# Grouped-query attention with a feed-forward branch: three vectors of the first group rotated first, maxima in a row, and no filling passes on TensorE

## The chip, the core and the metric

One NeuronCore of a Trainium2 chip. The time is the device time of one execution in microseconds (us), the median of the runs. The engines are TensorE (PE; its weight loads are PEld), VectorE (DVE), ScalarE (ACT), GpSimd (POOL) and the queue of SyncE (SP), which issues all DMAs here.

## What is computed

A layer with two branches over x of 4 batches, 512 rows, 128 columns. Both read the normalised x; their results are added to x.

```python
xn = _layernorm(x)
# attention: 16 query heads, 4 key/value heads, 64 wide
q = _rms_norm((xn @ Wq.T).reshape(b, l, 16, 64), q_norm_w)
k = _rms_norm((xn @ Wk.T).reshape(b, l, 4, 64), k_norm_w)
v = (xn @ Wv.T).reshape(b, l, 4, 64)
# all rows but the first are rotated
q_img * cos + _rotate_half(q_img) * sin        # the same for k
attn = softmax(q @ k.T)                        # 4 query heads share a key head
out = (attn @ v) @ Wo.T
# feed-forward: 3 blocks of linear (int4 weights + LoRA), layernorm, gelu, linear, + residual
return x + attention(xn) + ffn(xn)
```

## The kernel before

The work is 16 groups: 4 batches (b) by 4 key heads (g), group n = 4 b + g, each with 4 query heads of 512 rows. `attention_ffn` writes the instruction stream of each engine by hand; engines meet only in semaphores. A group goes through these stages:

1. Project: for each of 4 tiles of 128 rows, `project` multiplies x by the group's weights in three passes (high and low parts, for precision) of 384 columns: 4 query vectors of 64 columns, then the key, then the value. ScalarE copies the first 320 into `raw`, the value into `v_one`.
2. Rotate: `rotate` on GpSimd makes `rotated` from `raw` with the tables `cos_w` and `sin_w` and scales it with the root mean square of each vector (`ss`, `sum_eps`, `rms_rs`). The buffers `raw` and `rotated` are two each, used in turn; there is one `crossed`.
3. Turn: TensorE transposes `rotated` in three uses of a scratch bank, ("turn", n, j): j = 0 the key with one query vector, j = 1 and 2 two query vectors each. ScalarE rounds them to the high part (`q_hi`, `k_hi`), VectorE subtracts that for the low part (`q_split`, `k_lo`), and SP copies the high part of two query vectors into `q_split` (`copy_hi`).
4. Maxima: 16 tiles of 128 query rows by 512 keys on TensorE (`max_tile`, `max_tile_hi`, two banks `max_ps`), each reduced on VectorE (`reduce_max`). Tile i is written when the maximum of tile i - 2 is taken. The maxima of 4 or 8 tiles are transposed to a row ("maxrow"), copied by ScalarE and put into `q_hi` by a DMA, so that the scores come out with the maximum subtracted.
5. Scores: 16 slots s (query head s // 4, key tile s % 4). `score_tile` makes two passes, ScalarE takes the exponent, and `pv_tile` multiplies by the values one head later. In each slot TensorE also does pieces of the groups ahead and of the feed-forward.

For group 0 everything is special. x is normalised, its transpose taken, and groups 0 and 1 are projected before any scores. `rotate_0` rotates group 0 on VectorE, tile by tile, all five vectors (4 q, 1 k; `NV` = 5, 320 columns): it sums the squares that ScalarE has made (`early_squares`), multiplies by the tables, adds, and multiplies by GpSimd's power of the sums (`early_rs`). The tables themselves are built from small ones by `build_table(engine, n, c)`: n = 0 the 1024 cells of the four q, n = 1 the 256 of the key, c = 0 cosine, 1 sine. GpSimd builds n = 0, VectorE n = 1. `copy_first` and `place_first` bring the maxima of head 0 and of head 1 into place as soon as 4 tiles of each are reduced; head 0's row is what the first score waits for. `GROUP_0` lists which scratch uses stand in which slot of group 0, `GROUP_0_MAX` which tiles of maxima (group, tile). The two scratch banks are taken alternately in the order of the list `EARLY`; a use waits until the use before it in the same bank has been read.

VectorE's order in group 0 is a plain list at the end of its block: `rotate_0`, four maxima, `split` of turns (0, 1) and (0, 0), two maxima, statistics of the next x, and so on. GpSimd's order is: the q tables, the two powers, `rotate(1)`, `next_xn(1)`, the dequantised feed-forward weights, `rotate(2)`, `rotate(3)`, then the loop over the groups. Group 3's first turn, ("turn", 3, 0), stands in slot 2 of group 1.

`keep_busy(count, ps)` issues passes on TensorE whose result nothing reads: ten after the last projection, two after the transposes, three and six around the first row of maxima.

## Time and profile before

| | us |
|---|---|
| median of 3 runs | 565.36 |
| lowest and highest | 563.04, 568.53 |
| the profiled execution | 563.88 |
| its span | 562.1 |
| TensorE busy in it | 545.5 (97%) |
| VectorE busy | 382.5 (68%) |
| ScalarE busy | 323.5 (58%) |
| GpSimd busy | 284.2 (51%) |

The span is the time from the first to the last instruction on the core; all times of rows are from its start. Rows of a timeline merge neighbouring instructions of one form ("x4"), and neighbours overlap a little, since a duration includes the pipeline's ends. An idle time in brackets is what the engine waited just before, with what ended it. The granted clock of TensorE (PEclk) is a share of 2.4 GHz: 1.00 or, at its lower level of 1.2 GHz, 0.50.

### The profile page before, as it was taken

Reading aid. Unit: us, or ns where it says so; the run is one execution under the profiler, and the core shown is the slowest. Engines: PE = TensorE matmul, PEld = TensorE weight load, DVE = VectorE, ACT = ScalarE, POOL = GpSimd, SP = SyncE. Lnnn points to the kernel's source line nnn. Section 1 sums busy time; section 2 is a strip of 40 time slices with the busy share of each in tenths; the row PEclk is TensorE's granted clock in tenths of the full one; section 3 lists DMA queues with packets and bytes.
Section 4 is the critical chain, followed back from the end, with each engine's and each line's share of the span. In section 5 each row is a group of like instructions: output and inputs, shape, how many; then the busy total and the mean of one; then the engine's idle time right before and its main releaser. Section 6 shows DMA issues by size and latency. Waiting matters only on the chain.

```text
span 562.1 us, 9765 instructions
## 1 busy us (share of the span) xinstructions
PE 545.5 (97%) x3708; PEld 490.1 (87%) x3708; DVE 382.5 (68%) x780; ACT 323.5 (58%) x624; POOL 284.2 (51%) x172
## 2 busy tenths in 40 slices
PE   3799999999999999999999999999999999999998
PEld 2567889898999989899899989999899998889897
DVE  6985897677766776766666677666667766665423
ACT  4657557576575737557554755757465564636341
POOL 4799918648093562918457390845729093000000
PEclk9989999999999999999999999999999999999999
DMA  7021210100010000100001000100001010010000
GB/s 210 19 59 39 57 37 2 21 20 19 20 37 21 3 19 20 39 21 13 17 11 39 20 20 20 20 25 15 20 19 39 20 21 17 3 39 1 21 1 19
DMA packets 11166, 15.25 MB, mean 27 GB/s; under 512 B 1424, under 2 KB 8368, under 8 KB 11120
## 3 DMA queue, kind: packets, MB, share of 16 engines
q1 hardware_dynamic: 11120, 14.63, 11.3%
q8 instruction: 30, 0.49, 0.4%
q14 instruction: 16, 0.13, 0.1%
HBM read 5.05 MB, written 1.05 MB: 11 GB/s over the span
## 4 chain that ended last, share of the span: by engine, by line
PE 93%; DVE 3%; ACT 2%; issue 1%; DMA 0%; POOL 0%; DVEq 0%; POOLq 0%
PE pv_ps L782 37%; PE score_ps L768 11%; PE score_ps L769 10%; PE max_ps L723 10%; PE scratch_ps L696 8%; PE scratch_ps L702 2%; PE scratch_ps L899 2%; PE scratch_ps L910 2%; PE scratch_ps L704 2%; PE scratch_ps L703 2%; PE scratch_ps L803 1%; PE scratch_ps L804 1%; PE scratch_ps L805 1%; PE max_ps L731 1%; PE score_ps L811 1%
## 5 line engine op out<-in xcount | busy, mean ns | idle before, releaser
L782 PEld LDWEIGHTS pv_ps<-v_one,probs 128*128 128x128 f32 x2016 | 264.0, 191 | 22.2 <-issue 1.3
L782 PE MATMUL pv_ps<-v_one,probs 128*128 128x65 f32 x2016 | 252.5, 268 | 0.0
L1021 DVE TENSOR_REDUCE neg_max<-max_ps 128x1 f32<-128x512 f32 x256 | 173.1, 685 | 70.6 <-PE max_ps L723 64.8
L558 ACT ACTIVATE probs<-score_ps 128x512 f32<-128x512 f32 x256 | 152.3, 595 | 118.8 <-PE score_ps L769 114.9
L768 PE MATMUL score_ps<-q_split,k_hi 128*128 128x512 f32 x256 | 121.0, 472 | 0.0
L769 PE MATMUL score_ps<-q_hi,k_lo 65*128 65x512 f32 x256 | 101.3, 396 | 0.0
L723 PE MATMUL max_ps<-k_hi,q_split 128*128 128x512 f32 x237 | 94.4, 401 | 0.9 <-DVE neg_max L1021 0.8
L463 POOL TENSOR_TENSOR rotated<-raw 128x1280 f32<-128x1280 f32 x12 | 28.3, 2361 | 108.5 <-ACT v_one L524 108.5
L1014 DVE TENSOR_TENSOR q_split<-scratch_ps,q_hi 64x512 fp32r<-64x512 f32 x62 | 42.7, 689 | 19.8 <-ACT q_hi L538 19.3
L723 PEld LDWEIGHTS max_ps<-k_hi,q_split 128*128 128x128 f32 x237 | 44.7, 190 | 12.1 <-DVE neg_max L1021 2.3
L471 POOL TENSOR_TENSOR rms_rs<-sum_eps,minus_half 128x20 f32<-128x20 f32 x15 | 53.2, 3544 | 1.2
L768 PEld LDWEIGHTS score_ps<-q_split,k_hi 128*128 128x128 f32 x256 | 48.8, 191 | 4.9 <-issue 3.9
L527 ACT ACTIVATE raw<-scratch_ps 128x320 f32<-128x320 f32 x64 | 27.9, 436 | 42.7 <-PE scratch_ps L704 42.7
L769 PEld LDWEIGHTS score_ps<-q_hi,k_lo 65*128 65x128 f32 x256 | 49.0, 191 | 3.7 <-issue 2.9
L465 POOL TENSOR_TENSOR crossed<-raw,sin_w 128x640 f32<-128x640 f32 x30 | 46.2, 1562 | 1.5 <-DVE rotated L1102 1.5
L538 ACT ACTIVATE q_hi<-scratch_ps 64x512 fp32r<-64x512 f32 x60 | 35.6, 593 | 14.9 <-PE scratch_ps L696 12.5
L469 POOL TENSOR_TENSOR rotated<-raw,cos_w 128x1280 f32<-128x1280 f32 x15 | 43.8, 2920 | 0.0
L472 POOL TENSOR_TENSOR rotated<-rotated,crossed 128x1280 f32<-128x1280 f32 x15 | 43.7, 2913 | 0.0
L481 POOL TENSOR_TENSOR f_var<-f_mv,ln_eps 128x4 f32<-128x4 f32 x12 | 2.4, 203 | 78.2 <-DVE f_mv L1181 78.2
L475 POOL TENSOR_TENSOR rotated<-rotated,rms_rs 128x1280 f32<-128x1280 f32 x15 | 35.0, 2334 | 1.2
L1046 DVE TENSOR_TENSOR o_lo<-scratch_ps,o_hi 128x512 fp32r<-128x512 f32 x31 | 21.3, 688 | 17.8 <-ACT o_hi L542 17.8
L696 PE MATMUL scratch_ps<-ident,rotated 128*128 128x128 f32 x188 | 28.4, 274 | 2.5 <-DVE rotated L1102 1.3
(136 smaller groups left out, 667.6 us busy)
## 6 DMA issues: line engine op xcount, KB each, us to landing
q_split<-q_hi SPq DMA_DIRECT2D x32, 256.0 KB, 3.0
out_tok<-x SPq DMA_DIRECT2D x5, 256.0 KB, 3.3
out<-out_tok SPq DMA_DIRECT2D x3, 256.0 KB, 3.6
xn_t<-w_proj SPq DMA_DIRECT2D x1, 576.0 KB, 5.9
h<-x SPq DMA_DIRECT2D x2, 256.0 KB, 3.2
o_tok<-wo SPq DMA_DIRECT2D x1, 512.0 KB, 3.4
q_hi<-max_row SPq DMA_DIRECT2D x31, 4.0 KB
o_tok<-qweights SPq DMA_DIRECT2D x1, 384.0 KB, 5.3
```

Source lines behind the costliest of these rows:

```text
L465: nc.gpsimd.tensor_tensor(halves(crossed[:])[:, :, :, s, :], halves(r[:])[:, :, :, 1 - s, :], halves(sin_w[:])[:, :, :, s, :], ALU.mult).t ...
L469: nc.gpsimd.tensor_tensor(dst[:], r[:], cos_w[:], ALU.mult).then_inc(pool_step, 1)
L471: nc.gpsimd.tensor_tensor(rms_rs[:], sum_eps[:], minus_half[:], ALU.pow).then_inc(pool_step, 1)
L472: nc.gpsimd.tensor_tensor(dst[:], dst[:], crossed[:], ALU.add).then_inc(pool_step, 1)
L558: nc.scalar.activation(probs[s // NT % 2][:, s % NT, :], score_ps[s % 2][:], ACT.Exp).then_inc(exp_done, 1)
L696: last = nc.tensor.transpose(ps[:, c * P:(c + 1) * P], tiles(c), ident[:])
L723: nc.tensor.matmul(max_ps[s % 2][:], q_split[slot][:, s // NT, (s % NT) * P:(s % NT + 1) * P], k_hi[slot][:], start=True, stop=True).then_ ...
L768: nc.tensor.matmul(score_ps[s % 2][:], k_hi[g][:, keys], q_split[g][:, hd, :], start=True, stop=False)
L769: nc.tensor.matmul(score_ps[s % 2][:], k_lo[g][0:65, keys], q_hi[g][0:65, hd, :], start=False, stop=True).then_inc(score_full, 1)
L782: last = nc.tensor.matmul(pv_ps[hd % 2][:, c * 65:(c + 1) * 65], probs[hd % 2][:, kc, c * P:(c + 1) * P], v_one[slot][:, kc, :], start=(kc ...
L1014: last = nc.vector.tensor_tensor(q_split[slot][64:128, head, :], ps[64 * k:64 * k + 64, :], q_hi[slot][0:64, head, :].bitcast(F32), ALU.su ...
L1021: nc.vector.tensor_reduce(neg_max[slot][:, s:s + 1], max_ps[s % 2][:], AX.X, ALU.max, negate=True).then_inc(max_done, 1)
```

## The change

- The query columns of a projection are stored in another order: vectors 2 and 3 first, then 0 and 1, then the key. `rotate_0` on VectorE takes only the last 192 columns (`FIRST`: q0, q1, k; `NF` = 3). The first 128 (`SECOND`: q2, q3) are rotated by GpSimd behind it, in five multiplications and additions and one power; their sum of squares is made by VectorE after `rotate_0`, between two weight splits.
- VectorE builds all four tables. GpSimd builds none.
- Projections (2, 0) and (2, 1) are issued before the first scores, in the two score banks, between the first maxima. The other projections move one slot ahead, and the turns of group 1 one or two slots back: (1, 0), (1, 1), (1, 2) in slots 7, 8, 9. `xn_turn` and the first part of the LoRA product share slot 10.
- VectorE takes maxima 6 to 11 in a row. The split of q2 and q3 and the statistics of the next x stand behind them, ahead of maxima 12 to 15. The last two steps of rotation 1 (an addition and a multiplication of 1280 columns) move from GpSimd to VectorE, behind maximum 15; GpSimd waits for them before rotation 2, since `crossed` is one buffer.
- `rotate(1)` on GpSimd starts behind the pair's work.
- ScalarE rounds the first turns before it squares group 1, and the second pair after the two projections. On SP, head 0's row is placed before the copy of the second pair. Head 1's row is transposed in slot 2, not 1.
- The 21 passes of `keep_busy` are gone.

```diff
-MAX_HI = 3
+MAX_HI = 4
-GROUP_0 = {0: [("proj", 2, 1)], 1: [("proj", 2, 2)], 2: [("proj", 2, 3)], 3: [("proj", 3, 0)], 4: [("proj", 3, 1)],
-           5: [("proj", 3, 2)], 6: [("maxrow", 0, 1), ("turn", 1, 0)], 7: [("proj", 3, 3), ("turn", 1, 1)],
-           8: [("turn", 1, 2)], 9: [("xn_turn", 1)], 10: [("lora", 0)], 11: [("lora", 1)], 13: [("turn", 2, 0)],
+GROUP_0 = {0: [("proj", 2, 2)], 1: [("proj", 2, 3)], 2: [("proj", 3, 0)], 3: [("proj", 3, 1)], 4: [("proj", 3, 2)],
+           5: [("proj", 3, 3)], 6: [("maxrow", 0, 1)], 7: [("turn", 1, 0)], 8: [("turn", 1, 1)],
+           9: [("turn", 1, 2)], 10: [("xn_turn", 1), ("lora", 0)], 11: [("lora", 1)], 13: [("turn", 2, 0)],
...
@@ SP
             copy_hi(0, 0)
+            place_first(0, max_first[:])
             copy_hi(0, 1)
-            place_first(0, max_first[:])
...
@@ GpSimd
-            pool.wait_ge(tab_in, 16 * 2)
-            pool.wait_ge(xn_tok_ready, 1)
-            for c in range(2):
-                build_table(nc.gpsimd, 0, c)
...
+            pool.wait_ge(rotated_ready, 1)
+            pair = rotated[0][:, :, SECOND]
+            nc.gpsimd.tensor_tensor(pair, raw[0][:, :, SECOND], cos_w[:, :, SECOND], ALU.mult).then_inc(early_pair_step, 1)
+            for s in range(2):
+                nc.gpsimd.tensor_tensor(halves(crossed[:])[:, :, 0:2, s, :], halves(raw[0][:])[:, :, 0:2, 1 - s, :],
+                                        halves(sin_w[:])[:, :, 0:2, s, :], ALU.mult).then_inc(early_pair_step, 1)
+            pool.wait_ge(early_pair_step, 3)
+            nc.gpsimd.tensor_tensor(pair, pair, crossed[:, :, SECOND], ALU.add).then_inc(early_pair_step, 1)
+            early_power(2, second_cells, early_pair_step)
...
+            nc.gpsimd.tensor_tensor(pair4, pair4, pair_rs.unsqueeze(3).to_broadcast([P, NT, 2, DH]),
+                                    ALU.mult).then_inc(early_pair_ready, 1)
...
+                if m == 1:
+                    return
                 nc.gpsimd.tensor_tensor(dst[:], dst[:], crossed[:], ALU.add).then_inc(pool_step, 1)
...
+            pool.wait_ge(pool_step, 6)
+            pool.wait_ge(rotated_ready, 2)
             rotate(2, last_two(2), 0, squares_done=True)
...
@@ ScalarE
+            first_hi()
             act.wait_ge(early_half_turned, NT)
             square(1, [early["proj", 1, t] for t in (NT - 2, NT - 1)], 1)
-            act.wait_ge(dve_step, NT)
-            copy_raw(early["proj", 2, 0], 2, 0)
-            first_hi()
+            first_proj(0)
             copy_first(0, max_first[:])
+            first_proj(1)
+            second_hi()
...
@@ TensorE
-            pe.wait_ge(w_lo_ready, 3)
-            project(early["proj", 2, 0], 2, 0)
-            keep_busy(10, score_ps[0][:])
             for j in (1, 0):
                 turn_heads(early["turn", 0, j], 0, 0, j)
-            for t in range(NT):
-                last = nc.tensor.transpose(pv_ps[1][:, t * P:(t + 1) * P], rotated[0][:, t, P:2 * P], ident[:])
-            last.then_inc(early_turn_full, 1)
-            keep_busy(2, score_ps[0][:])
-            for s in range(NT):
-                first_max_tile(s)
-            keep_busy(3, score_ps[0][:])
+            pe.wait_ge(w_lo_ready, 3)
+            project_to(score_ps[0], 2, 0).then_inc(early_proj_full, 1)
+            first_max_tile(0)
+            first_max_tile(1)
+            project_to(score_ps[1], 2, 1).then_inc(early_proj_full, 1)
+            first_max_tile(2)
+            first_max_tile(3)
             first_max_row(0)
             first_max_tile(4)
             first_max_tile(5)
-            keep_busy(6, score_ps[1][:])
+            pe.wait_ge(early_pair_ready, 1)
+            for t in range(NT):
+                last = nc.tensor.transpose(pv_ps[1][:, t * P:(t + 1) * P], rotated[0][:, t, SECOND], ident[:])
+            last.then_inc(early_turn_full, 1)
...
@@ VectorE
             split_w(0)
+            dve.wait_ge(tab_in, 16 * 2)
+            build_table(nc.vector, 0, 0)
+            build_table(nc.vector, 1, 0)
             split_xn(0, full(dve, early["xn_turn", 0])[:])
-            dve.wait_ge(tab_in, 16 * 2)
-            for c in range(2):
-                build_table(nc.vector, 1, c)
+            build_table(nc.vector, 0, 1)
+            build_table(nc.vector, 1, 1)
             split_w(1)
-            split_w(2)
             rotate_0()
...
+            dve.wait_ge(pool_step, 5)
+            nc.vector.tensor_tensor(rotated[1][:], rotated[1][:], crossed[:], ALU.add).then_inc(pool_step, 1)
+            dve.wait_ge(pool_step, 6)
+            d3 = rotated[1][:].rearrange("p t (j d) -> p (t j) d", d=DH)
+            nc.vector.tensor_tensor(d3, d3, rms_rs[:].unsqueeze(2).to_broadcast([P, NT * NV, DH]),
+                                    ALU.mult).then_inc(rotated_ready, 1)
...
-        "w_proj": t(np.concatenate([w_q, w_k, w_v], 2)),
+        "w_proj": t(np.concatenate([w_q[:, :, P:], w_q[:, :, :P], w_k, w_v], 2)),
```

In VectorE's row from the end of the first rotation (the multiplication by `early_rs`) to the first splits of group 1 (`k_lo`), before:

```order
L1102 TENSOR_TENSOR rotated<-rotated,early_rs 128x640 x2
L1001 TENSOR_REDUCE ss<-rotated 128x20
L1036 TENSOR_TENSOR w_lo<-xn_t,w_hi 128x384
L1021 TENSOR_REDUCE neg_max<-max_ps 128x1 x4
...
L1021 TENSOR_REDUCE neg_max<-max_ps 128x1 x2
L983 BN_STATS ln_stats<-h 128x6 x4
L989 BN_AGGR ln_mv<-ln_stats 128x2 x4
L1021 TENSOR_REDUCE neg_max<-max_ps 128x1 x2
L1133 TENSOR_TENSOR q_split<-pv_ps,q_hi 64x512 x2
L1021 TENSOR_REDUCE neg_max<-max_ps 128x1 x4
L1001 TENSOR_REDUCE ss<-rotated 128x20
L1021 TENSOR_REDUCE neg_max<-max_ps 128x1 x4
L1009 TENSOR_TENSOR k_lo<-scratch_ps,k_hi 64x512
```

and now, from maxima 4 and 5 on:

```order
L1055 TENSOR_REDUCE neg_max<-max_ps 128x1 x2
L1035 TENSOR_REDUCE ss<-rotated 128x20
L1055 TENSOR_REDUCE neg_max<-max_ps 128x1 x6
L1173 TENSOR_TENSOR q_split<-pv_ps,q_hi 64x512 x2
L1017 BN_STATS ln_stats<-h 128x6 x4
L1023 BN_AGGR ln_mv<-ln_stats 128x2 x4
L1035 TENSOR_REDUCE ss<-rotated 128x20
L1055 TENSOR_REDUCE neg_max<-max_ps 128x1 x4
L1182 TENSOR_TENSOR rotated<-rotated,crossed 128x1280
L1185 TENSOR_TENSOR rotated<-rotated,rms_rs 128x1280
L1043 TENSOR_TENSOR k_lo<-scratch_ps,k_hi 64x512
```

The statistics and the q split moved behind maximum 11, and two operations of 1280 columns came in behind maximum 15.

GpSimd's row from the first layernorm's power (`ln_rs`) to the start of rotation 2 (the second `crossed`), now, with what each waits for:

```order
L447 TENSOR_TENSOR ln_rs<-ln_var,minus_half 128x4 [waits ln_varred]
L454 TENSOR_TENSOR early_rs<-early_sum_eps,minus_half 128x6 [waits early_half] x2
L464 TENSOR_TENSOR rotated<-raw,cos_w 128x4x128 [waits scratch_free0,rotated_ready,scratch_free1,tables_set]
L466 TENSOR_TENSOR crossed<-raw,sin_w 128x4x2x32 x2
L469 TENSOR_TENSOR rotated<-rotated,crossed 128x4x128 [waits early_pair_step]
L454 TENSOR_TENSOR early_rs<-early_sum_eps,minus_half 128x8 [waits early_half]
L474 TENSOR_TENSOR rotated<-rotated,early_rs 128x4x128 [waits early_pair_step]
...
L525 TENSOR_TENSOR o_tok<-o_tok,h 128x768 [waits deq]
L486 TENSOR_TENSOR crossed<-raw,sin_w 128x20x32 [waits scratch_free1,scratch_free0,rotated_ready,pool_step]
```

Two tables of 1024 cells left it, six operations of the pair came in, and its second rotation starts with a wait for VectorE.

## Rows read from the trace of the kernel before

**Rows 1.** Page, part 4: the chain that ended last, by engine.

```profile
PE 93%; DVE 3%; ACT 2%; issue 1%; DMA 0%; POOL 0%; DVEq 0%; POOLq 0%
```

**Rows 2.** By stretches: busy per engine (PE, PEld, DVE, ACT, POOL), PEclk, DMA.

```profile
25.70:29.10 3.40, 2.80 (x9) 1.45 (x10) 3.30 (x6) 1.60 (x4) 3.32 (x4) 1.00 0.65 134
29.10:32.50 3.40, 3.40 (x9) 2.65 (x9) 3.30 (x12) 0.00 (x0) 3.40 (x1) 0.50 0.11 24
...
45.00:50.00 5.00, 4.47 (x34) 3.87 (x32) 1.00 (x2) 4.36 (x11) 4.92 (x2) 1.00 0.00 1
62.00:74.60 12.60, 11.93 (x88) 10.74 (x87) 10.63 (x20) 8.21 (x15) 9.29 (x4) 1.00 0.33 83
```

**Rows 3.** Timeline of TensorE: start, duration, instruction, count, idle before.

```profile
28.88 2.77 PE L811 MATMUL score_ps<-xn_hi,w_hi 128*128 128x512 f32 x6
31.45 0.63 PE L768 MATMUL score_ps<-q_split,k_hi 128*128 128x512 f32 x1
...
47.71 0.63 PE L696 MATMUL scratch_ps<-ident,rotated 128*128 128x128 f32 x4 [0.53 <-DVE k_lo L1009]
...
74.61 0.61 PE L696 MATMUL scratch_ps<-ident,rotated 128*128 128x128 f32 x4
```

**Rows 4.** Timeline of GpSimd.

```profile
9.95 2.60 POOL L325 TENSOR_TENSOR sin_w<-probs 128x1024 f32<-128x1024 f32 x1
...
18.87 2.14 POOL L452 TENSOR_TENSOR early_rs<-early_sum_eps,minus_half 128x10 f32<-128x10 f32 x1 [1.01 <-DVE early_sum_eps L1073]
...
25.99 2.92 POOL L469 TENSOR_TENSOR rotated<-raw,cos_w 128x1280 f32<-128x1280 f32 x1
...
41.41 3.05 POOL L465 TENSOR_TENSOR crossed<-raw,sin_w 128x640 f32<-128x640 f32 x2
...
69.11 2.33 POOL L475 TENSOR_TENSOR rotated<-rotated,rms_rs 128x1280 f32<-128x1280 f32 x1
```

**Rows 5.** Timeline of VectorE.

```profile
9.29 0.69 DVE L1041 TENSOR_TENSOR xn_lo<-scratch_ps,xn_hi 128x512 fp32r<-128x512 f32 x1 [1.51 <-ACT xn_hi L629]
9.90 0.41 DVE L325 TENSOR_TENSOR cos_w<-probs 128x256 f32<-128x256 f32 x1
10.23 2.60 DVE L325 TENSOR_TENSOR sin_w<-probs 128x256 f32<-128x256 f32 x1
...
13.69 0.47 DVE L1067 TENSOR_REDUCE early_ss<-probs 128x5 f32<-128x320 f32 x1
...
14.49 0.54 DVE L1088 TENSOR_TENSOR rotated<-raw,sin_w 128x160 f32<-128x160 f32 x2
...
20.80 1.54 DVE L1102 TENSOR_TENSOR rotated<-rotated,early_rs 128x640 f32<-128x640 f32 x2
...
25.33 2.63 DVE L1021 TENSOR_REDUCE neg_max<-max_ps 128x1 f32<-128x512 f32 x4 [0.89 <-PE max_ps L731]
28.00 1.39 DVE L1014 TENSOR_TENSOR q_split<-scratch_ps,q_hi 64x512 fp32r<-64x512 f32 x2
...
31.35 0.86 DVE L983 BATCH_NORM_STATS2 ln_stats<-h 128x6 f32<-128x128 f32 x4
```

**Rows 6.** Groups of VectorE by form: count, busy, mean ns of one, idle before.

```profile
L1001 DVE TENSOR_REDUCE ss<-rotated 128x20 f32<-128x1280 f32 x15 | 22.1, 1476 | 0.0
...
L1213 DVE TENSOR_TENSOR w_o_lo<-o_tok,w_o_hi 128x1024 fp32r<-128x1024 f32 x1 | 1.2, 1215 | 0.0
```

**Rows 7.** Timeline of ScalarE.

```profile
18.20 0.22 ACT L524 ACTIVATE v_one<-scratch_ps 128x64 f32<-128x64 f32 x1
...
23.54 0.59 ACT L575 ACTIVATE q_hi<-scratch_ps 64x512 fp32r<-64x512 f32 x1 [0.92 <-PE scratch_ps L696]
...
49.49 1.64 ACT L589 ACTIVATE h<-h,ln_shift,ln_rs 128x128 f32<-128x128 f32 x4
```

**Rows 8.** Timeline of the SP queue.

```profile
28.62 0.71 SPq L362 DMA_DIRECT2D q_hi<-max_first  x1
```

More of the change, by code:

```diff
@@ L443, in _, with early_power @@
             layernorm_power(1, 1, slice(0, NT))
[L445 to L450 removed]
+            def early_power(part, cells, done):
                 pool.wait_ge(early_half, part + 1)
                 nc.gpsimd.tensor_tensor(early_rs[:, cells], early_sum_eps[:, cells], minus_half[:, cells],
[L453 removed]
+                                        ALU.pow).then_inc(done, 1)
+            for part in range(2):
+                early_power(part, slice(part * 2 * NF, (part + 1) * 2 * NF), early_rms)
             pool.wait_ge(tables_set, 4)
+            for t in (NT - 2, NT - 1):
+                read(pool, early["proj", 0, t])
+            pool.wait_ge(rotated_ready, 1)
[7 more added lines that the diff above has]
+            early_power(2, second_cells, early_pair_step)
+            pool.wait_ge(early_pair_step, 5)
+            pair4 = pair.rearrange("p t (j d) -> p t j d", d=DH)
+            pair_rs = early_rs[:, second_cells].rearrange("p (t j) -> p t j", j=2)
+            nc.gpsimd.tensor_tensor(pair4, pair4, pair_rs.unsqueeze(3).to_broadcast([P, NT, 2, DH]),
+                                    ALU.mult).then_inc(early_pair_ready, 1)
             def rotate(m, last_two, parity, squares_done=False):
```

90 lines of the change are left out of this document (52 added, 38 removed).

## The prediction, made before the changed kernel ran

> **What bounds the kernel now.** First the chain that ended last: 93% of it is TensorE [rows 1], so away from the start of the program only TensorE's own work counts, and the change touches none of it. Then the table by stretches and TensorE's timeline for the start: before the first scores TensorE is busy 2.80 of 3.40 us (25.7 to 29.1), but part of this is passes that fill time; its granted clock is half (1.2 of 2.4 GHz) from 29.1 to 32.5, and from 62.0 to 74.6 it is busy 11.93 of 12.60 us at full clock [rows 2]. The first scores start at 31.65, when the last six filling passes are through (28.88 to 31.65; the row's 31.45 overlaps the pass before) [rows 3]. So before 31.65 the bound is a chain VectorE, TensorE, ScalarE, VectorE, and after it TensorE. A gain at the start is kept only if nothing between the first scores and the end makes TensorE wait longer than before. The latest place at which it can is the first use of the third rotation, the four transposes at 74.61 [rows 3]: GpSimd had ended that rotation at 69.11 + 2.33 = 71.44 [rows 4], 3.17 us earlier. Nothing in the later program is edited, so the time at which these transposes start decides the result. I work out that time.
>
> **Step 1, tables on VectorE alone.** Before, VectorE's 256-wide sine table took 2.60 us, its cosine table of the same size 0.41 [rows 5]; GpSimd's 1024-wide sine table ran 9.95 to 12.55 in the same stretch [rows 4]. VectorE now builds all four and GpSimd is idle: 1024 wide with two inputs from SBUF is 1.22 us [rows 6]. The two cosine tables, 1.2 + 0.4, now stand ahead of the low half of x, where VectorE idled 1.51 us; that half still ends at about 10.0 (9.29 + 0.69) [rows 5]. Then the sine tables 1.2 + 0.35 and one split of the weights, 0.5 (before, two of them filled 12.83 to 13.69): rotation starts at 12.05 instead of 13.69. Gain 1.65.
>
> The Trainium skill, GPSIMD Engine Reference, Specifications, lists GpSimd's SBUF interfaces as shared with VectorE, with contention for VectorE instructions that have two SBUF inputs. The pair 2.60 and 0.41 agrees with it.
>
> **Step 2, three vectors first.** Per tile the operations shrink from 320 to 192 columns. Two of them fill 13.69 to 14.49, 0.40 each, and the pair of 160-wide ones behind takes 0.54 [rows 5]; a column costs (1.22 - 0.41) / 768 = 1.05 ns [rows 5, 6], so each is 0.13 shorter, and so is each pair. Twelve of the first kind and four pairs save 12 x 0.13 + 4 x 0.13 = 2.1; the two multiplications of 640 columns (1.54 together) become 384 wide and save 0.6. Before: 13.69 to 22.34, 8.65 us. After: 8.65 - 2.1 - 0.6 + 0.35 (ScalarE's copies come later than VectorE wants them) = 6.3, so 18.35 instead of 22.34. Gain 4.0. The scratch banks that the transposes need are free at 18.42 (18.20 + 0.22) [rows 7], so this is about all that could be had there.
>
> **Step 3, up to the first scores.** Eight transposes and ScalarE's first copy followed the rotation by 1.2 (22.34 to 23.54 [rows 7]), so that copy starts at 19.6; two copies and a product later came the first maximum, 1.8 behind it (25.33 [rows 5]), so 21.4 now. VectorE meanwhile has two splits, a 512-wide sum and a small addition, about 1.8 us: hidden, with 1.2 to spare. Four maxima take 2.65, to 24.05; the row goes through ScalarE and a DMA issued at 24.7 (before 28.62) [rows 8]. Its landing is not in a row; it cannot have been later than 31.65, so it lies between 0 and 3.0 us; I take 2.0: 26.7. The other two vectors go to GpSimd. Prices from wider rows, by their width: 2.92 to 1.17, 3.05 for two to 1.25, addition 1.2, power of 8 cells 1.7 (10 cells 2.14), multiplication 2.33 to 0.95 [rows 4]: 6.3 us, and 0.5 of gaps: ready at 25.2, transposed at 26.1. Scores start at 26.9 instead of 31.65: 4.75 earlier.
>
> **Step 4, what VectorE owes.** From 21.4 it does, in its written order: maxima 0 to 3 (2.65), splits of q and k (1.39 + 0.7), maxima 4, 5 (1.3), sum of squares (1.48, [rows 6]), maxima 6 to 11 (3.9), the other q split (1.39), statistics of the next x (0.86 [rows 5], and 0.4 for their aggregation), sum of squares (1.48), maxima 12 to 15 (2.6), and two operations moved from GpSimd, addition and multiplication of 1280 columns. No row has these on VectorE; the nearest are 1.22 for 1024 and 1.48 for a 1280 sum [rows 6]: below 1.22, above 1.6 each; I take 1.42. Sum 20.95, so 42.35 with no wait. It does wait for TensorE in maxima 6 to 11: these are written in slots 0, 2 and 3 of the first group, one project and one or two scores apart. A 512-column pass is 0.46 at half clock (2.77 for six [rows 3]) and 0.23 at full, a projection of three 384-column passes twice or once 0.52. With the first slot at half clock I get waits of 0.35, 1.2 and 0.4, 2.0 together. VectorE ends the second rotation at 44.4, between 42.4 and 46.
>
> **Step 5, GpSimd behind it.** GpSimd now may start its next rotation only then; before it started at 41.41 [rows 4]. From 41.41 to 71.44 it worked through two rotations without a gap, 30.03 us. So the third rotation is ready at 44.4 + 30.03 = 74.4, and the 3.17 us of slack are gone: transposes at 74.4 against 74.61.
>
> **Step 6, TensorE's own way there.** Gains: 4.75 by step 3; one projection moved ahead of the scores 0.5; the bank wait before the transposes at 47.71, 0.53 [rows 3], gone by the new slots. Sum 5.8. Losses: half clock from 26.9 to about 29.1 instead of 31.65 to 32.5, 0.65; tiles 14 and 15 of the maxima wait for VectorE, which has 2.6 us of other work between maxima 11 and 12 that stood elsewhere before, 2.3; the first transposes of group 1 wait for 44.4, 0.95; a maximum waits for ScalarE, 0.45; and the LoRA product, now in slot 10 in the bank of the last transposes, waits for them to be read: 44.4 + 0.45 transposes + ScalarE's 1.2, 1.64 (normalising x), 0.6, 1.2, 0.6, 1.2 (512-column activations at 0.6 each) [rows 7], then VectorE to 53.7, where TensorE comes at 51.5: 2.2. Sum 6.5, less about 0.9 of slack that the old order had in the same stretch: TensorE reaches the place at about 74.4 as well.
>
> **Sum.** 74.61 - 74.4 = 0.2 gained of 4.75. The profiled execution took 563.88 (span 562.1 and 1.8 around it), so 563.7; it lies 1.5 below the median of the runs, 565.36, and by the median the forecast is 565.2. That is no change that a measurement of this kernel can tell: it takes about 1%, 5.6 us.
>
> The filling passes themselves are costed at nothing but the clock: they ran where TensorE waited, save the last six. Without them TensorE is busy little between 18.5 and 26.9. The one fall in the trace came after 2.80 busy of 3.40 us with fill, and lasted 3.4 us [rows 2]; each such stretch costs at most 1.7.
>
> **Rivals.**
> *A, the gain survives.* If VectorE ends at 42.4, GpSimd is ready at 72.4, 2.2 earlier; if the LoRA and tile waits are smaller too, up to 4.0 (4.75 - 0.65) arrive: 561.2 to 563.1. For it: the work itself is short. Against it: GpSimd's 30.03 us without a gap. It decides once VectorE ends before about 43.5.
> *B, the clock (slower).* The waits of 2.3 and 2.2 us in slots 5 and 10 leave TensorE idle much of a stretch, as nothing did there before (busy 4.47 of 5.00 at 45 to 50 [rows 2], clock full). If the clock falls after each as it did at 29.1, the second fall has no wait behind it to hide in: 1.2 to 2.9 later, 566.5 to 568. Decides if the clock row shows half anywhere after 36. The Trainium skill, TensorE: Matmul & The Clock Gate, Part 1, calls the throttled state the default, which activity releases; by it the first slots would be slow too. By this rule alone the result is B's.
> *C, contention.* GpSimd's pair work and VectorE's splits overlap from 18.4; at the price of the 2.60 us table this is 1.0 to 2.2 more before the first maximum, and VectorE ends at 46: ready 76, 1.4 later, 566.8. Against it: the splits are done by 20.2, 1.2 before the maxima can start, and absorb most of it.
> *D, the fill was worth more* than its time, as the clock stays half to 32.5 and beyond: part of B.
>
> **Chances.** Forecast (within about 1.2 of before) 0.5; A 0.2; B with D 0.2; C 0.1. Range: A down to 561.5, B and C up to 568. Faster by over 1% needs more than the whole 4.75: 0.03; slower by over 1% needs B twice over: 0.04; within 1% 0.93.
>
> **What would show it.** First maximum at 21.4 on VectorE; scores at about 26.9; the 1280-wide multiplication on VectorE ending at 44.4; GpSimd idle before its next crossed product until then; TensorE waiting at the LoRA product and at the third rotation's transposes, starting near 74.4. Wrong if GpSimd is ready well before TensorE arrives, if those transposes start before 73 or after 76, or if the clock is half after 36.

## The result, and the profile of the changed kernel

| kernel | median (lowest to highest), us | executions | profiled execution, us | its span, us | its mean granted clock |
|---|---|---|---|---|---|
| before | 564.39 (563.04 to 568.53) | 4 | 563.88 | 562.1 | 0.996 |
| changed | 579.72 (577.90 to 584.88) | 4 | 577.90 | 576.1 | 0.961 |

The changed kernel is slower: ratio 1.0274, 95% interval 1.0188 to 1.036. Here and below, ratios leave out executions over 1.5% above their kernel's fastest, while medians and clocks have all. The forecast was 565.2 with a range up to 568.0; the time lies 11.7 us outside it. The profiled execution of the changed kernel is the shortest of its four; the longest, 584.88, had a mean clock of 0.947.

The page of the changed kernel shows the cause in one line. It has the span, the TensorE clock in 40 slices of 14.4 us, and the chain that ended last:

```profile
span 576.1 us, 9732 instructions
...
PEclk9785589999999999999999999999999999999999
...
PE 92%; DVE 4%; POOL 1%; DMA 1%; issue 0%; ACT 0%; POOLq 0%; DVEq 0%
```

The chain still is TensorE's, as in [rows 1]. But the clock is at half (5) in the fourth and fifth slice, where the kernel before had only 8 or more everywhere. By stretches (busy of PE, PEld, DVE, ACT, POOL, then PEclk and DMA), the counterpart of [rows 2]:

```profile
25.70:29.10 3.40, 3.27 (x11) 2.45 (x11) 3.36 (x4) 1.92 (x4) 3.23 (x3) 0.50 0.00 1
29.10:32.50 3.40, 3.40 (x9) 2.46 (x10) 1.31 (x3) 2.03 (x5) 3.22 (x3) 0.50 0.38 77
...
39.50:43.50 4.00, 1.99 (x8) 1.09 (x8) 3.88 (x10) 1.07 (x3) 3.04 (x5) 0.99 0.00 0
43.50:77.50 34.00, 34.00 (x126) 28.37 (x126) 15.94 (x25) 12.52 (x23) 28.38 (x15) 0.50 0.13 31
77.50:90.00 12.50, 12.48 (x90) 11.19 (x90) 11.01 (x25) 7.62 (x15) 1.77 (x3) 1.00 0.21 42
```

In these rows "3.27 (x11)" stands for 3.27 us busy in 11 instructions. There are two stretches at half clock (1.2 GHz): 22.97 to 33.20, around the first scores, and 43.50 to 77.50. In the second TensorE is busy 34.00 of 34.00 us. Together they are 44.2 us at half, which is 22.1 us of lost clock; the mean clock says the same, as 3.9% of 576.1 is 22.5. Just ahead of the second stretch TensorE was busy only 1.99 of 4.00 us.

TensorE's timeline, the counterpart of [rows 3] (start, duration, instruction, count, idle before):

```profile
26.74 0.80 PE L809 MATMUL score_ps<-q_split,k_hi 128*128 128x512 f32 x1
...
42.39 1.06 PE L771 MATMUL max_ps<-k_hi,q_hi 64*128 64x512 f32 x2 [1.88 <-DVE neg_max L1055]
43.38 1.93 PE L823 MATMUL pv_ps<-v_one,probs 128*128 128x65 f32 x8
...
88.60 0.61 PE L733 MATMUL scratch_ps<-ident,rotated 128*128 128x128 f32 x4
```

The first scores start at 26.74, 4.7 earlier than before. The four transposes of the third rotation, on which the forecast was built, start at 88.60, which is 13.99 later than 74.61. The profiled times differ by 14.02 (577.90 and 563.88): the whole loss has happened by 88.60, and nothing behind it adds or takes away. Ahead of maxima 14 and 15 TensorE waited 1.88 us for VectorE. It did not wait ahead of the LoRA product, which it reached at 61.51, 10 us later than the forecast had it (51.5).

VectorE's timeline, counterpart of [rows 5], with the last two rows for the two operations of 1280 columns that GpSimd did before:

```profile
7.95 1.55 DVE L329 TENSOR_TENSOR cos_w<-probs 128x1024 f32<-128x1024 f32 x2
...
17.44 1.01 DVE L1138 TENSOR_TENSOR rotated<-rotated,early_rs 128x384 f32<-128x384 f32 x2
...
19.55 0.53 DVE L1109 TENSOR_TENSOR early_sum_eps<-early_ss,rms_eps 128x8 f32<-128x8 f32 x1
...
21.43 2.82 DVE L1055 TENSOR_REDUCE neg_max<-max_ps 128x1 f32<-128x512 f32 x4 [0.88 <-PE max_ps L771]
...
44.10 1.48 DVE L1182 TENSOR_TENSOR rotated<-rotated,crossed 128x1280 f32<-128x1280 f32 x1
45.61 1.49 DVE L1185 TENSOR_TENSOR rotated<-rotated,rms_rs 128x1280 f32<-128x1280 f32 x1
```

And GpSimd's, counterpart of [rows 4]:

```profile
24.87 1.04 POOL L474 TENSOR_TENSOR rotated<-rotated,early_rs 128x512 f32<-128x512 f32 x1
...
47.24 3.04 POOL L486 TENSOR_TENSOR crossed<-raw,sin_w 128x640 f32<-128x640 f32 x2 [3.40 <-issue]
...
76.74 2.33 POOL L498 TENSOR_TENSOR rotated<-rotated,rms_rs 128x1280 f32<-128x1280 f32 x1
```

The third rotation is ready at 76.74 + 2.33 = 79.07, and TensorE comes for it at 88.60. So GpSimd, 9.5 us early, isn't what holds the transposes; TensorE is late by itself, after 34 us at half clock.

### The profile page after: what moved, and what is told of

Its sections match the earlier page's. It is cut to its first block, busy times and chain, and to the rows that moved or that the text cites. A ratio compares the mean times of both kernels' runs of the same rounds, so it can differ in the third digit from the quotient of the medians.

```text
span 576.1 us, 9732 instructions
## 1 busy us (share of the span) xinstructions
PE 558.8 (97%) x3687; PEld 500.9 (87%) x3687; DVE 384.2 (67%) x786; ACT 323.9 (56%) x624; POOL 279.1 (48%) x174
## 3 DMA queue, kind: packets, MB, share of 16 engines
HBM read 5.05 MB, written 1.05 MB: 11 GB/s over the span
## 4 chain that ended last, share of the span: by engine, by line
PE 92%; DVE 4%; POOL 1%; DMA 1%; issue 0%; ACT 0%; POOLq 0%; DVEq 0%
PE pv_ps L823 37%; PE score_ps L809 11%; PE score_ps L810 10%; PE max_ps L763 10%; PE scratch_ps L733 8%; PE scratch_ps L743 2%; PE scratch_ps L933 2%; PE scratch_ps L944 2%; PE scratch_ps L745 2%; PE scratch_ps L744 2%; PE scratch_ps L844 1%; PE scratch_ps L845 1%; PE scratch_ps L846 1%; PE max_ps L771 1%; PE scratch_ps L788 1%; DVE neg_max L1055 1%
## 5 line engine op out<-in xcount | busy, mean ns | idle before, releaser
L823 PEld LDWEIGHTS pv_ps<-v_one,probs 128*128 128x128 f32 x2016 | 271.1, 196 | 23.3 <-issue 2.2
L823 PE MATMUL pv_ps<-v_one,probs 128*128 128x65 f32 x2016 | 259.4, 273 | 0.0
L809 PE MATMUL score_ps<-q_split,k_hi 128*128 128x512 f32 x256 | 123.9, 484 | 0.2 <-DMA q_hi<-max_row 0.2
L810 PE MATMUL score_ps<-q_hi,k_lo 65*128 65x512 f32 x256 | 103.7, 405 | 0.0
L763 PEld LDWEIGHTS max_ps<-k_hi,q_split 128*128 128x128 f32 x236 | 45.1, 192 | 12.2 <-DVE neg_max L1055 2.2
L809 PEld LDWEIGHTS score_ps<-q_split,k_hi 128*128 128x128 f32 x256 | 50.1, 196 | 5.4 <-issue 3.9
L810 PEld LDWEIGHTS score_ps<-q_hi,k_lo 65*128 65x128 f32 x256 | 50.4, 197 | 3.6 <-issue 2.9
L562 ACT ACTIVATE q_hi<-scratch_ps 64x512 fp32r<-64x512 f32 x60 | 35.6, 593 | 14.0 <-PE scratch_ps L733 11.7
L495 POOL TENSOR_TENSOR rotated<-rotated,crossed 128x1280 f32<-128x1280 f32 x14 | 40.7, 2910 | 0.0
L498 POOL TENSOR_TENSOR rotated<-rotated,rms_rs 128x1280 f32<-128x1280 f32 x14 | 32.7, 2334 | 1.1
L733 PE MATMUL scratch_ps<-ident,rotated 128*128 128x128 f32 x188 | 30.2, 287 | 0.3 <-DVE rotated L1138 0.3
```

What stands on the lines that cost most here:

```text
L495: nc.gpsimd.tensor_tensor(dst[:], dst[:], crossed[:], ALU.add).then_inc(pool_step, 1)
L733: last = nc.tensor.transpose(ps[:, c * P:(c + 1) * P], tiles(c), ident[:])
L763: nc.tensor.matmul(max_ps[s % 2][:], q_split[slot][:, s // NT, (s % NT) * P:(s % NT + 1) * P], k_hi[slot][:], start=True, stop=True).then_ ...
L809: nc.tensor.matmul(score_ps[s % 2][:], k_hi[g][:, keys], q_split[g][:, hd, :], start=True, stop=False)
L810: nc.tensor.matmul(score_ps[s % 2][:], k_lo[g][0:65, keys], q_hi[g][0:65, hd, :], start=False, stop=True).then_inc(score_full, 1)
L823: last = nc.tensor.matmul(pv_ps[hd % 2][:, c * 65:(c + 1) * 65], probs[hd % 2][:, kc, c * P:(c + 1) * P], v_one[slot][:, kc, :], start=(kc ...
```

## The experiments

Theory T: the loss is the clock alone. The time that the head gained is eaten on the way, as forecast, and two things that the change does lower the clock: it takes away the passes of `keep_busy`, and it makes TensorE wait in slot 5 (maxima 14 and 15) and in slot 10 (LoRA). Three rivals stand against it. H: the 21 passes taken out of the start are the whole cause. W: the waits and the longer chain of the new order cost the time, and the clock only follows. R, from the second round of runs on: the clock falls in group 0 without any wait.

The filling passes in the experiments are those of the kernel before, 512 columns of w_hi and xn_hi into a bank that nobody needs at that time. They compute nothing that is used. "Head fill" is 15 of them: 4 behind the first projection of group 2, 3 behind the second, 4 behind maximum tile 3, 4 behind tile 5. The kernel before had 21 there. "Slot fill" is

```diff
+                if s == 5:
+                    pe.wait_ge(exp_done, s)
+                    keep_busy(9, score_ps[(s + 1) % 2][:])
```

ahead of the two maximum tiles of slot 5, and the same under `s == 10` ahead of `lora(use[1])`.

All in one table; the clock is the mean granted clock over the span, over all executions of the kernel. "f1" and "e5" in the column of edits are the runs of that name. The ratio is to the kernel before as it ran beside them. For the last six rows the spread of the clock is itself a finding.

| run | edit | median (lowest to highest), us; n | ratio, 95% | clocks |
|---|---|---|---|---|
| e1_fill_head | changed + head fill | 578.04 (575.96 to 579.43); 4 | 1.0252, 1.0215 to 1.0289 | 0.964 to 0.970 |
| e2_fill_slot5 | changed + 8 in slot 5 | 577.14 (575.59 to 581.85); 4 | 1.0242, 1.0185 to 1.0298 | 0.96 to 0.973 |
| e4_burst_slot7 | changed + 10 in slot 7 | 579.69 (575.71 to 581.22); 4 | 1.0262, 1.0207 to 1.0318 | 0.958 to 0.973 |
| f4_slots_5_and_10 | changed + 8 in slot 5, 9 in slot 10 | 572.83 (570.42 to 575.53); 4 | 1.0148, 1.0068 to 1.0228 | 0.978 to 0.982 |
| f1_head_slot5 | changed + head fill + 9 in slot 5 | 571.85 (571.07 to 573.06); 4 | 1.0109, 1.0064 to 1.0155 | 0.982 to 0.985 |
| e5_fill_all_waits | f1 + 9 in slot 10 | 565.80 (565.59 to 571.13); 10 | 1.0023, 0.998 to 1.0065 | seven at 0.999 or above, three 0.987 to 0.991 |
| e3_before_no_fill | before, all 21 passes out | 569.80 (566.70 to 576.90); 10 | 1.0066, 1.0017 to 1.0115 | 0.963 to 0.991 |
| e7_before_last_six | before, 15 out, the last six kept | 566.58 (564.05 to 573.78); 10 | 1.0025, 0.9979 to 1.007 | 0.972 to 0.996 |
| e6_order_back | e5, VectorE reordered, no fill in slot 5 | 566.47 (564.64 to 576.97); 10 | 1.0005, 0.9964 to 1.0046 | six at 0.991 or above, four 0.970 to 0.973 |
| f2_dense_slot11 | e6 + 6 in slot 11 | 566.02 (564.84 to 577.40); 10 | 0.9992, 0.9956 to 1.0028 | seven at 0.999 or above, three 0.972 |
| e8_end_on_gpsimd | e6, two operations back on GpSimd | 576.17 (567.85 to 576.86); 4 | 1.0106, 0.9971 to 1.0241 | 0.970 to 0.987 |
| f3_shorter_chain | several, see below | 577.53 (563.96 to 577.62); 6 | none | one 0.997, five 0.966 to 0.967 |

**All waits filled.**

> The changed kernel with filling passes in every long wait of TensorE up to slot 10: 15 at the start (as in e1_fill_head), 9 in slot 5 ahead of maxima 14 and 15, 9 in slot 10 ahead of the LoRA product, where TensorE waited 2.12 us in e2_fill_slot5. Theory T (each wait of about 2 us lets the clock fall, and the mixed work of group 0 keeps it low for 20 to 40 us): no stretch at half clock after the first scores, 562 to 567 us. Rival W (the new order itself costs the time): 572 us or more with the clock full. Rival R (the clock falls in group 0 without a wait too): a low stretch of 20 us or more remains, 572 us or more.

Measured: 565.8, the time of the kernel before, with no stretch at half clock. Stretches of this kernel:

```profile
26.50:43.50 17.00, 16.62 (x81) 11.69 (x80) 14.84 (x26) 9.59 (x24) 12.36 (x10) 1.00 0.19 48
43.50:77.50 34.00, 32.07 (x212) 26.62 (x212) 25.82 (x41) 20.19 (x38) 29.69 (x14) 1.00 0.20 47
```

In the 34 us in which the changed kernel did 126 matmuls, this one does 212 (nine of them filling) and has 1.93 us to spare. Its timelines show the chain of the forecast, undisturbed by the clock (TensorE; L850 is the matmul of `keep_busy`):

```profile
38.00 2.25 PE L850 MATMUL score_ps<-xn_hi,w_hi 128*128 128x512 f32 x9
...
45.10 0.66 PE L733 MATMUL scratch_ps<-ident,rotated 128*128 128x128 f32 x4 [0.66 <-DVE rotated L1200]
...
52.42 2.32 PE L850 MATMUL score_ps<-xn_hi,w_hi 128*128 128x512 f32 x9
...
75.24 0.66 PE L733 MATMUL scratch_ps<-ident,rotated 128*128 128x128 f32 x4
```

```profile
43.55 1.49 DVE L1200 TENSOR_TENSOR rotated<-rotated,rms_rs 128x1280 f32<-128x1280 f32 x1
```

```profile
45.18 3.05 POOL L486 TENSOR_TENSOR crossed<-raw,sin_w 128x640 f32<-128x640 f32 x2 [3.41 <-issue]
...
72.85 2.33 POOL L498 TENSOR_TENSOR rotated<-rotated,rms_rs 128x1280 f32<-128x1280 f32 x1
```

The second rotation is ready at 45.04 (43.55 + 1.49), the third at 75.18 (72.85 + 2.33), and the transposes start 0.06 later. TensorE gets there at the same time by itself: it has no idle time in front of them, and follows its products of 74.29 by 0.95, where the kernel before took 0.83 (73.78 to 74.61). So W falls: with the same new order, and without half clock, the loss is gone. R falls for this execution, which has no low stretch at all. T stands: passes that compute nothing, in places where TensorE waited, give back 13.9 us by the medians (579.72 to 565.80) and 12.2 by the profiled executions.

It is not quite level with the kernel before, though. At a clock of 0.999 or 1.0 this kernel takes 565.6 to 566.2 and the kernel before 563.0 to 563.4. It is 0.4% behind at equal clock, and level at the median because the kernel before loses some clock too in most of its executions. Of the 1.8 us between the two profiled executions (565.66 and 563.88), 0.6 have come about by the third rotation's transposes (75.24 against 74.61); where the rest arises was not looked into.

**Which wait costs what.**

> The changed kernel with 15 filling passes of 512 columns put back on TensorE between the early projections, maxima and the first scores (4, 3, 4 and 4), nothing else changed. Theory T (the clock falls in the wait for maxima in slot 5 and the mixed work of group 0 at half clock does not raise it again): the first low stretch, 22.97 to 33.2 in the changed kernel, goes or shrinks and VectorE ends the second rotation some 2 us earlier, but the wait in slot 5 stays and so does the long low stretch behind it: about 575 us, half clock from about 43 to 77. Rival H (the passes taken out of the start are the whole cause): clock full after 33, 563 to 566 us. Rival W (the waits of the new order cost the time, the clock only follows): no change, about 579 us.

Stretches of this kernel before, at and behind its wait in slot 5, and the wait:

```profile
18.50:26.50 8.00, 7.97 (x35) 5.28 (x36) 6.13 (x11) 4.77 (x10) 7.80 (x7) 1.00 0.16 34
...
37.00:41.00 4.00, 1.71 (x9) 1.04 (x8) 3.88 (x12) 1.07 (x3) 2.54 (x5) 1.00 0.00 0
41.80:75.50 33.70, 33.70 (x125) 28.06 (x125) 15.58 (x24) 12.41 (x23) 27.98 (x15) 0.50 0.13 32
```

```profile
40.39 1.10 PE L771 MATMUL max_ps<-k_hi,q_hi 64*128 64x512 f32 x2 [2.16 <-DVE neg_max L1064]
```

The head fill removes the first low stretch (full clock up to 41) and leaves the second as it was: 33.7 us at half, entered behind 1.71 busy of 4.00. 1.7 us of 579.7 come back, which lies within the scatter of the two kernels' executions. So H falls: the passes taken out of the start are not by themselves the loss. T had the stretch right and the time 3 us too low (575); by the time alone W's 579 was the nearer, and only e5 tells the two apart.

> The changed kernel with 8 filling passes of 512 columns in slot 5 of group 0, ahead of maxima 14 and 15, where TensorE waited 1.88 us for VectorE. Theory T: the clock does not fall at 43.5, the 34 us at half clock are gone, worth 17 us less the waits that come up in their place: 561 to 566 us. Rival H: the start is unchanged, so about 579 us. Rival W: about 579 us, or a little more for the passes.

Here the head is left without fill, and slot 5 is filled. Stretches, and TensorE's rows of the burst and of the LoRA product:

```profile
39.50:43.00 3.50, 3.50 (x12) 2.41 (x11) 3.42 (x11) 1.15 (x3) 0.66 (x2) 0.50 0.02 5
43.00:46.50 3.50, 3.50 (x13) 3.12 (x13) 1.84 (x3) 1.15 (x3) 2.73 (x4) 0.59 0.00 0
46.50:50.00 3.50, 3.50 (x21) 2.48 (x20) 1.91 (x3) 0.13 (x1) 0.00 (x0) 1.00 0.00 0
```

```profile
45.41 2.21 PE L850 MATMUL score_ps<-xn_hi,w_hi 128*128 128x512 f32 x8
...
62.04 1.22 PE L883 MATMUL scratch_ps<-w_ffn,y_tok 32*128 32x128 f32 x8 [2.12 <-DVE q_split L1055]
```

The low stretch that began at 25.3 goes on to 46.0 and ends while the eight passes run (45.41 to 47.6), 0.6 us after their start. The next begins at 63, behind the wait of 2.12 in slot 10, and lasts to 87. T's 561 to 566 us missed by 11: it had reckoned with one trigger. Slot 10 is one of its own, and filling one wait only moves the fall to the next. That the low stretch did not end at 33.2 here, as it had in the profile of the changed kernel with the same instructions up to there, says that its length differs between executions.

> The changed kernel with the 15 filling passes at the start and the 9 in slot 5, but none in slot 10: e5_fill_all_waits less its last nine. It isolates the second wait. Theory T: TensorE waits 2.1 us ahead of the LoRA product in slot 10 at about 52 to 54, the clock falls within 4 us of it and stays at half for 15 to 30 us; 8 to 14 us above e5_fill_all_waits, 572 to 580 us. If only the wait in slot 5 mattered, the clock stays full and the time is that of e5_fill_all_waits, 565 to 566 us.

> The changed kernel with filling passes in slots 5 (8) and 10 (9) only, none at the start: e2_fill_slot5 with the wait ahead of the LoRA product filled too. It prices the first fall. Theory T: half clock from about 23 or 25 to about 46, where the dense passes of slot 5 are, and full behind it; 21 us low cost about 10 us of TensorE's work, of which VectorE's and GpSimd's chain hides some: 567 to 571 us. If the passes at the start are needed for the later stretches as well, the clock falls again after 50: 574 us or more.

With head and slot 5 filled (f1) one stretch is left, 55 to 76. This is the wait ahead of it, with the stretches around its two ends:

```profile
54.86 1.54 PE L888 MATMUL scratch_ps<-w_ffn,y_tok 32*128 32x128 f32 x8 [2.12 <-DVE q_split L1060]
```

```profile
54.00:55.00 1.00, 0.14 (x1) 0.17 (x2) 0.70 (x2) 0.47 (x1) 1.00 (x2) 1.00 0.61 123
55.00:56.00 1.00, 1.00 (x8) 1.00 (x8) 0.00 (x0) 0.00 (x0) 1.00 (x1) 0.71 0.00 0
...
75.00:76.00 1.00, 1.00 (x6) 1.00 (x6) 0.97 (x2) 0.00 (x0) 0.17 (x1) 0.55 0.08 16
76.00:77.00 1.00, 1.00 (x8) 0.87 (x7) 0.75 (x2) 0.41 (x1) 0.00 (x0) 1.00 0.96 197
```

It costs 571.85 - 565.80 = 6.1 us by the medians, or 4.9 by the two ratios to the kernel before (1.0109 - 1.0023). This is the cleanest price of a single wait here, since nine passes in slot 10 are all that tells f1 from e5; the expectation had 8 to 14. With both slots filled and no head fill (f4) it is 572.83; the clock is at half from 23 to 33.9, and in the profiled execution again from 60.2 to 71. So the fill of slot 10 and that of the head are each needed. The head and slot 10 filled and slot 5 left as it is was not run.

**What ends a low stretch.**

> The changed kernel with 10 dense passes of 512 columns in slot 7 of group 0, where its clock is at half, 4.3 us of work that the kernel does not need. Theory T with the addition that dense passes raise the clock where the mixed work does not: half clock from 43.5 to about 53 to 57 only, full after it; 20 us less at half clock is 10 us, minus 4.3 for the passes: 571 to 575 us. If density does not matter, the clock stays at half to about 77 and the passes add 2 to 4.3: 581 to 584 us. Rivals H and W both say 581 to 584.

Ten dense passes in slot 7, in the middle of the low stretch, which in this execution had begun at 25.3 and not ended since (TensorE's row, then the stretches):

```profile
52.97 4.05 PE L850 MATMUL score_ps<-xn_hi,w_hi 128*128 128x512 f32 x10
```

```profile
53.00:56.00 3.00, 3.00 (x9) 2.42 (x8) 0.69 (x1) 2.69 (x7) 3.00 (x3) 0.50 0.00 0
56.00:57.00 1.00, 1.00 (x6) 0.78 (x6) 0.00 (x0) 0.23 (x1) 0.92 (x2) 0.89 0.00 0
57.00:60.00 3.00, 3.00 (x25) 2.75 (x24) 0.61 (x2) 1.50 (x3) 3.00 (x1) 1.00 0.00 0
```

The clock rises at 56.1, while the burst runs, and not at 77 as in the changed kernel; a score product that took 0.77 (at 51.26) takes 0.48 (at 57.66). The time is no better (579.69, expected 571 to 575), since the burst itself took 4.05 us at half clock and the clock fell again at 66, behind a wait of 1.29 for the LoRA product. In the group's own work, TensorE's rows busy without a gap, the low stretch had lasted 34 us.

**The passes of the kernel before.**

> The kernel before without its 21 filling passes, order and rotation unchanged. Theory T: the clock falls early, the first scores start up to 2.7 us sooner, but there is no wait of 2 us in group 0 of that order; either the clock rises again as in the changed kernel at 33.2, then 563 to 567 us, or it is caught low in group 0 and the time is above 570. Rival H: the passes are the whole cause, so 575 to 580 us. Rival W: the order is the cause, so 561 to 565 us.

> The kernel before with only its last six filling passes (those directly ahead of the first scores); the other 15 are out. Theory T with the addition that dense passes raise the clock: low from about 21 as in e3_before_no_fill, but full again within about 4 us of the six passes, by 36 at the latest instead of 62: 564 to 567 us. Against it (the early passes are what counts, by keeping the clock up): low to about 60 as in e3_before_no_fill, 568 to 572 us.

Stretches of e3 (all 21 out), profiled at 576.9:

```profile
21.00:34.00 13.00, 8.79 (x24) 5.55 (x24) 10.44 (x20) 6.02 (x11) 11.44 (x7) 0.50 0.20 41
34.00:62.00 28.00, 28.00 (x86) 20.90 (x85) 10.31 (x19) 12.92 (x30) 23.64 (x16) 0.50 0.07 20
```

and of e7 (the last six kept), profiled at 573.12:

```profile
21.00:35.00 14.00, 10.79 (x30) 7.21 (x30) 10.66 (x22) 5.67 (x11) 12.44 (x7) 0.52 0.18 38
35.00:58.00 23.00, 22.48 (x128) 16.57 (x126) 15.07 (x23) 18.28 (x41) 22.53 (x16) 1.00 0.19 47
58.00:76.00 18.00, 18.00 (x71) 15.52 (x71) 8.83 (x15) 4.90 (x9) 13.32 (x7) 0.53 0.10 30
```

Without any pass the old order takes 566.7 to 576.9, though no wait was added to it; the first scores start at 32.13, so not even the six passes ahead of them (2.77 us, [rows 3]) give time back. With the six kept, the stretch at half that begins at 21 ends at 35 instead of 62 in the profiled executions, and the median is 3.2 lower. So the six passes of the kernel before, which I had counted as a part of the waiting, most likely bought the clock for the slots behind them. This rests on one profile each and on medians; by the ratios, 1.0066 and 1.0025, the intervals overlap. H (575 to 580) and W (561 to 565) both miss the median of e3, 569.80; a part of the changed kernel's low clock thus does not need the new waits. At 58 the clock fell again in e7, with TensorE busy 22.48 of 23.00 before it: that fall has no wait near it, and its cause stays open.

**Attempts at a kernel better than both.**

> e5_fill_all_waits, with the wait in slot 5 taken away instead of filled: VectorE does the statistics of the next x behind maxima 4 and 5 and the split of q2 and q3 behind maximum 7, as before the change, so that only a sum of squares (1.48 us) stands between maxima 11 and 12; no passes in slot 5. Theory T: wait in slot 5 under 0.7 us, no fall of the clock there, same time as e5_fill_all_waits within 1.5 us. If what the clock needs is dense passes and not the absence of a wait, it falls in spite of it: 572 us or more.

> e6_order_back with 6 more dense passes of 512 columns in slot 11, behind the second LoRA product. In e6_order_back four of ten executions had a clock of 0.97 and were 10 us longer, and the profiled one fell to half at about 57, behind the LoRA products (32 of 128 rows) and with no wait near. Theory T with the addition that it is thin work, not only a wait, that lets the clock fall: all executions within 2 us of each other, 564.5 to 567 us, clock 0.99 or more. If the fall is chance, three to five of ten are again about 575 us.

e6 takes the wait of slot 5 away instead of filling it. VectorE's list is reordered (and nothing is filled in slot 5):

```diff
             sum_squares(1, 1)
-            for s in range(6, 12):
-                reduce_max(0, s)
+            x_stats(1)
+            x_aggregate(1).then_inc(ln_agg, 1)
+            reduce_max(0, 6)
+            reduce_max(0, 7)
...
-            x_stats(1)
-            x_aggregate(1).then_inc(ln_agg, 1)
+            for s in range(8, 12):
+                reduce_max(0, s)
             sum_squares(2, 0)
```

At full clock it takes 564.6 to 565.6 (five executions), a little better than e5 and still no better than the 563.0 to 563.4 of the kernel before. The longest waits it leaves are 1.35 us in slot 2 and 1.05 ahead of the first transposes of group 1. Four of ten executions fell to 0.970 to 0.973 and took 575 to 577. The profiled one, which is none of these four (clock 0.991), had the clock at half from 57 to 68, again with no wait there, behind the LoRA products of 32 rows. This is the fall of rival R. Six passes behind these (f2) were to make all executions alike. They did not: seven of ten had a clock of 0.999 or above, and three took 577. The profiled one is one of the three and had the clock at half from 34.5 to 65, which begins just behind the wait in slot 2. A mean clock of 0.972 is about 32 us at half, the length of that stretch and three times that of the one at 57; the four long executions of e6 may have had it too, but none of them was profiled. Why the same instructions hold the clock in one execution and lose it in the next is not settled.

> e6_order_back with the last two steps of rotation 1 (1280 columns each) back on GpSimd, so that VectorE has 3 us less behind maximum 15 and GpSimd does not wait for it. By the prediction's steps 4 and 5, with the clock full: rotation 1 ready at about 39 to 42 on GpSimd instead of 44.4, the transposes of group 1 without a wait, the third rotation ready at about 73 instead of 74.4: 1 to 2 us faster than e6_order_back. If GpSimd's chain is not what holds the place, the same time as e6_order_back within 0.5.

This gave the addition and multiplication of 1280 columns back to GpSimd. I expected its next rotation to start sooner; it starts later. GpSimd in e8:

```profile
46.25 3.03 POOL L486 TENSOR_TENSOR crossed<-raw,sin_w 128x640 f32<-128x640 f32 x2
```

and in e6:

```profile
44.17 3.04 POOL L486 TENSOR_TENSOR crossed<-raw,sin_w 128x640 f32<-128x640 f32 x2 [4.12 <-issue]
```

On GpSimd the two operations stand in a row with the next x and the dequantisation, 3.6 us, which in e6 run ahead of VectorE's two operations and cost nothing. The expectation had left these out. Of the 2.08 us between the two starts 1.0 had come in before (the multiplication by `cos_w` starts at 30.90 and 29.92), so 1.1 belong to the move. In this trace the move to VectorE, which I took for a cost, is the shorter chain; the times of e8 can't say, as no execution of it had a full clock.

> An attempt at a version that beats both: the changed kernel with the 15 passes at the start; VectorE does the statistics and the split of q2 and q3 between maxima 7 and 8; the addition of rotation 1 is back on GpSimd and only its multiplication stays on VectorE, so that GpSimd starts rotation 2 when its own work allows; both LoRA products in slot 11, so that the first does not wait for its bank, with 5 dense passes behind them. By the prediction's steps 4 to 6: no wait over 1 us in slots 5 and 10, GpSimd's rotation 2 starts at about 43 instead of 45.18 (e5_fill_all_waits), the third rotation ready at about 73.1; 2 us faster than e5_fill_all_waits and 1 us faster than the kernel before where the clock stays full, 562 to 564 us. If the clock falls in what waits remain, 570 or more.

This was e6 with maxima 6 and 7 ahead of the statistics, the addition on GpSimd, no passes in slot 10, both LoRA products in slot 11 and five passes behind them. One execution had a clock of 0.997 and took 563.96, level with the kernel before; five had 0.966 to 0.967 and took 577.3 to 577.6. The clock was at half from 35.9, behind two short waits on TensorE, of which the longer is

```profile
34.46 1.07 PE L772 MATMUL max_ps<-k_hi,q_hi 64*128 64x512 f32 x2 [0.74 <-DVE neg_max L1068]
```

No version beat the kernel before. Of the two ways to treat a wait, filling it (e5) held the clock at 0.987 or more in ten of ten executions, and reordering it away left falls to 0.97 in four of ten (e6), three of ten (f2) and five of six (f3).

## Why the prediction was wrong

*Tables, three vectors first (steps 1 and 2): right.* Rotation multiplied by 18.45 (17.44 + 1.01), forecast 18.35.

*First scores (step 3): right.* First maximum 21.43 (21.4), the pair ready on GpSimd at 24.87 + 1.04 = 25.91 (25.2, 0.7 too early), scores 26.74 (26.9).

*VectorE's list (step 4): right at full clock.* The multiplication of 1280 columns ended at 45.04 in e5 (forecast 44.4, bounds 42.4 to 46). The two operations took 1.48 and 1.49, forecast 1.42. In the changed kernel it ended at 47.10, outside the bounds: VectorE waited 4.43 us for maxima 6 to 11 (0.56, 3.31 and 0.56), where the forecast had 2.0 and e5 1.93. The cause is the half clock to 33.20, which the forecast had ending at 29.1. The wait ahead of maxima 14 and 15 was 1.88 (2.3), that ahead of the LoRA product 2.12 in e2 and f1 (2.2).

*GpSimd behind it (step 5): right.* It waited 3.40 us, and then took 47.24 to 79.07, 31.8 us (forecast 30.03); in e5 45.18 to 75.18, 30.0.

*TensorE's own way (step 6): the step that failed*, and with it the paragraph on the filling passes and the top of rival B. The term is the clock. Step 6 gave it 0.65 us, for half clock up to about 29.1, and the paragraph on the filling passes gave each further stretch "at most 1.7", from the one stretch of 3.4 us in [rows 2]. Measured, the stretches last 10.2 and 34.0 us, and all of them together cost 12 to 14; the one that can be isolated costs 4.9 to 6.1 (f1 against e5). The waits themselves were named at their places and sized within 0.5 us (1.88 against 2.3; 2.12 in e2 and f1 against 2.2). The row was read rightly and used wrongly. The stretch of before had six dense passes in it (28.88 to 31.65, [rows 3]), which the change takes away; with them the low stretch of the old order ended at 35, without them at 62 (e7 and e3). A length that the removed thing had most likely brought about was taken as a constant.

Of the signs that the prediction named, VectorE's multiplication, TensorE's wait at the LoRA product and the transposes near 74.4 did not show in the changed kernel, and all three of its signs of being wrong did: GpSimd ready 9.5 us ahead of TensorE, transposes at 88.60, half clock after 36.

*Rival A, the gain survives:* did not happen. Full clock does not bring it back; in e5 the transposes start at 75.24, 0.6 later than before.

*Rival B, the clock (chance 0.2):* this is the nearest to what happened. Its sign held (half clock after 36), and so did the fall behind the wait in slot 5. Its second fall, behind slot 10, never came in the changed kernel, as the first stretch went on through it; it shows in e2 and f1, where slot 5 is filled. Its 566.5 to 568 was 12 us short. An upper end that let half clock last from the wait in slot 5 to the third rotation's transposes, some 30 us (44.4 to 74.6 in my own sum), up to half of them lost, would have reached to 565 + 15 = 580 and held the result.

The Trainium skill, TensorE: Matmul & The Clock Gate, Part 1, calls the throttled state the default, which activity releases. The trace agrees as far as the first slots go, which the rule had slow too: clock 0.50 at 25.70 to 32.50, also at 3.40 busy of 3.40. It does not agree in the second stretch, where TensorE's rows are busy 34.00 of 34.00 us and the clock stays at 0.50; there the measurement decides.

*Rival C, contention:* small. VectorE's addition of 8 cells took 0.53 in the row at 19.55 while GpSimd worked on the pair, against 0.17 for 6 cells at 13.62, and the first maximum was not moved. The Trainium skill, GPSIMD Engine Reference, Specifications, has the SBUF interfaces shared between the two, with contention for VectorE instructions with two SBUF inputs; the 0.53 is in keeping with it. It cost nothing.

*Chances.* 0.93 for within 1% was far too sure for a sum in which one term had a single row behind it, and that row belonged to what the change deletes.

## What to carry to other kernels

A pass that only keeps TensorE busy is priced by the clock that it holds for the work behind it, and not by its own time: look at how long the kernel's own work would stay at half clock if nothing dense ended it, and take that as the upper end of the range. A new wait of about 2 us on TensorE, in a stretch that was full, did not cost 2 us here: the one in slot 10 cost 5 to 6, and the waits of slots 5 and 10 with the emptier head together 12 to 14. Before an order is changed for a gain at the head, fill such waits; ordering them away held the clock less surely here. Read the granted clock of every execution, and compare kernels at equal clock as well as by the median.
